# VectorE's stages in a hand-written order: the tile gate one tile behind its silu, five pauses, new rates

## The chip, the cores and the metric

The kernel runs on one core of a Trainium2 chip, in one launch. The metric is the device time of the whole program in microseconds. The chip's matrix engine is TensorE (PE in the rows), the others are VectorE (DVE), ScalarE (ACT), GpSimd (POOL) and SyncE (SP), which here only issues DMAs.

## What is computed

One layer over x[16, 512, 256], all float32, with 16 heads of 16:

```python
x = x + gated_deltanet(layernorm(x))     # scan over the first axis of x, 512 rows as batch
x = x + ffn(layernorm(x))
x = x + attention(layernorm(x))          # rms-normed q and k, rope, causal softmax
x = x + ffn(layernorm(x))

def _step(Sm, inputs):                   # gated deltanet, per head
    q_t, k_t, v_t, beta_t = inputs
    Sk = jnp.einsum('bhde,bhe->bhd', Sm, k_t)
    delta = v_t - Sk
    Sm = Sm + beta_t[..., None] * jnp.einsum('bhd,bhe->bhde', delta, k_t)
    o_t = jnp.einsum('bhde,bhe->bhd', Sm, q_t)

def ffn(x):                              # 16 experts, top 4 of each token, and a shared one
    scores = sigmoid(xt @ gate_w.T); idx = top_k(scores + gate_b, 4)
    w = 2.5 * scores[idx] / sum(scores[idx])
    h = silu(gate) * up                  # gate, up = split(xt @ w13_e.T); INTER = 128
    y = sum_e w_e * (h @ w2_e.T) + shared expert
```

The layer's first axis has length 16 and its second 512: the deltanet's scan runs over the 512 positions with the 16 as batch.

## The kernel before

**Two halves.** The first half is the deltanet with its FFN, in four quarters of 128 positions; the second is the softmax attention, in 16 blocks, with its FFN. The deltanet's state is a serial loop on VectorE: a step is five instructions (`step`, L1177 to L1189) in three parts, the first with three of them. Beside the steps of quarter q run the projections of quarter q + 1 (`project`), the attention rows of quarter q - 1 (`first_rows`, 16 of them: dots L917, four masks on VectorE L1213, values L928, four copies on ScalarE L1571, output projection L945, add on VectorE L1219), and the FFN of its four units (`heads`). Quarter 0 has only projections. The last quarter's rows and units come after the fourth scan.

**A unit of the FFN** (`head`, 512 tokens): statistics on VectorE, norm, transposes, logits, score on ScalarE and GpSimd, top 4 on VectorE (L1326), then twice for the shared expert up-projection, silu, gate on VectorE (L1357 or L1362), down-projection and residual add on VectorE (L1369). Units form ten groups. After a group's units its tokens are routed (`route`); `heads` then puts for each 128 tokens a scaling on GpSimd (`x_row`, L1764) and four indirect DMAs (`x_move`, L1774) that scatter them into buckets by expert. A group of four units has 80 tiles of 128 rows.

**A tile** (`tiles`) is one turn of a loop that handles several tiles at different lags: load of the rows (`t_in`, SyncE, L1885), load of the expert's weights (`t_weight`, SyncE, L1894, a register read ahead of it, three buffers), transposes (`t_turn`, L1104) and their copy (`t_turned`, L1661), up-projection (`t_up`, L1114), silu on ScalarE and gate on VectorE (`t_gate`: L1668 and L1442 in the first 12 units, L1670 with tanh and then L1132 and L1448 from unit 12 on), down-projection of the tile before (`t_down`, L1122) and copy and store of the one before that (`t_out`, L1676 and L1901). At every fourth tile TensorE reads four expert numbers into registers (L1097). When a group's tiles are done, `sums` puts four gathers (`y_in`, L1784) and four multiply-adds on VectorE (`y_sum`, L1460) for each 128 tokens.

**What sets the order.** `stages()` writes one list of stages. Every engine goes through that list in order and waits by semaphores; none leaves its own order. The parts above are generators that yield a cost (mostly `LIGHT` = 0.35 or more) between two stages. In the scans each part of a step gives every generator a credit, its rate: so rate and yields say how many parts of steps stand between two stages. `ROW_RATE` is for `first_rows`, `HEAD_RATE` for `heads`, `TILE_RATE` for `tiles`, `SUM_RATE` for `sums`, `PROJECT_RATE` for `project`. In the second half the yields count turns of the attention's loop, and the rates named do not act. Seven of the eight PSUM banks are shared by all: a list of free banks, first in, first out (`misc`), with the semaphore value by which the last user is done. Where it is empty a generator yields and tries again. The dots of attention (L990 for the maximum, L1008 for the weights) take one each; the maximum (L1291, VectorE) and the exponential (L1626, ScalarE) release them. The slots of silu (`sil`) and gate results (`hid`) are three each.

## Time and profile before

| what | value |
|---|---|
| median of 3 runs | 5786.71 us (5778.68 to 5789.56) |
| the profiled execution | 5785.18 us |
| its span in the trace | 5783.9 us |
| TensorE busy | 3664.9 us, 63% |
| VectorE busy | 3736.1 us, 65% |
| ScalarE busy | 2043.3 us, 35% |
| GpSimd busy | 1447.9 us, 25% |
| mean granted TensorE clock | 0.80 |

The page of the profile gives each engine's busy time and the costliest groups of instructions, with the idle time of their engine before them and what ended it. Cut by stages, the span has the scans of quarters 0 to 3 from 148 to 576, 589 to 1221, 1237 to 1923 and 1938 to 2585 us, and the rest to 5784 us. In the scans 1 to 3 the tiles come last: the gates run from 1033.3 to 1209.2 us in scan 1. In the second half eleven of the sixteen blocks of attention take 125 to 160 us.

The granted clock is given as a share of TensorE's 2.4 GHz; 0.5 is the lower level of 1.2 GHz.

### The profile page before, as it was taken

To read this page: it belongs to the slowest core of one execution; us is meant where nothing else is said; L and a number is where in the kernel's file an instruction comes from. 1 tells how busy PE (TensorE), PEld (TensorE's weight loads), DVE (VectorE), ACT (ScalarE), POOL (GpSimd) and SP (SyncE) were. 2 spreads that over 40 slices of the span, in tenths; PEclk is the share of its full clock that TensorE was granted. 3 is DMA by queue.
4 is the path that set the end of the run, shared out by engine and by line. 5 is a ranking of instruction groups with operands and counts; after the bars stand their busy time and mean duration, and the time that the engine had idled before them with its cause. 6 is when DMAs were issued, how large, how long until landed. Compare 5 with 4: busy or idle time off the path is not lost.

```text
span 5783.9 us, 84249 instructions
## 1 busy us (share of the span) xinstructions
PE 3664.9 (63%) x27412; PEld 2726.3 (47%) x27412; DVE 3736.1 (65%) x9655; ACT 2043.3 (35%) x5040; POOL 1447.9 (25%) x1737
## 2 busy tenths in 40 slices
PE   5330662765528554366558888876899589957864
PEld 4220542654416433354445655653666256634654
DVE  1999888578876788664256756663666366655423
ACT  4220221322214111130135655543665255634432
POOL 2110116023160322404241023025000720044334
PEclk8665776887759666696679998987999699987987
DMA  2320112753128420473243334323333333333577
GB/s 81 130 83 2 55 57 70 214 151 96 43 85 233 133 65 32 149 210 114 89 134 93 92 115 127 107 60 98 93 99 99 108 117 104 91 115 120 169 225 210
DMA packets 478735, 646.34 MB, mean 112 GB/s; under 512 B 73440, under 2 KB 337120, under 8 KB 478176
## 3 DMA queue, kind: packets, MB, share of 16 engines
q1 hardware_dynamic: 429152, 506.67, 29.2%
q0 software_dynamic: 49152, 134.28, 7.3%
q8 instruction: 227, 3.72, 0.3%
q14 instruction: 204, 1.67, 0.1%
HBM read 405.04 MB, written 235.67 MB: 111 GB/s over the span
## 4 chain that ended last, share of the span: by engine, by line
PE 31%; DVE 10%; issue 8%; ACT 3%; POOL 3%; DMA 2%; another core or an unknown queue 2%; SPq 1%; DVEq 0%; ACTq 0%; POOLq 0%
PE psum L1114 6%; PE psum L1122 3%; PE psum L1024 3%; PE psum L969 3%; PE psum L1008 2%; DVE psum L1291 2%; PE psum L1010 2%; PE psum L990 2%; PE psum L1104 1%; POOL xbuck L1774 1%; PE psum L979 1%; DVE acc L1460 1%; PE psum L1012 1%; PE psum L1045 1%
## 5 line engine op out<-in xcount | busy, mean ns | idle before, releaser
L1114 PE MATMUL psum<-xgT,w 128*128 128x128 f32 x5376 | 783.6, 292 | 118.4 <-ACT xgT L1661 54.9
L1784 POOL DMA_INDIRECT yg<-ybuck,words x512 | 522.9, 1021 | 1228.1 <-issue 700.7
L1114 PEld LDWEIGHTS psum<-xgT,w 128*128 128x128 f32 x5376 | 705.4, 203 | 187.4 <-issue 103.9
L1291 DVE CUSTOM_DVE_ANT_0 psum<-psum,region 128x128 f32<-128x128 f32 (+3 forms) x1024 | 475.6, 519 | 270.8 <-PE psum L990 233.5
L1626 ACT ACTIVATE region<-psum 128x512 f32<-128x512 f32 (+3 forms) x1024 | 412.9, 441 | 517.0 <-PE psum L1012 362.3
L1122 PE MATMUL psum<-w_w2T,hid 128*128 x1344 | 450.2, 419 | 182.3 <-DVE hid L1448 67.7
L1774 POOL DMA_INDIRECT xbuck<-srow,words x512 | 518.7, 1013 | 157.6 <-issue 129.5
L1661 ACT ACTIVATE xgT<-psum 128x256 f32<-128x256 f32 x672 | 256.7, 382 | 548.1 <-PE psum L1104 530.0
L1008 PE MATMUL psum<-region 128*128 128x512 bf16 (+3 forms) x1024 | 322.5, 322 | 184.7 <-DVE region L1291 105.4
L1104 PE MATMUL psum<-w_ident,xg 128*128 128x128 f32 x1344 | 273.7, 288 | 212.6 <-DMA xg<-xbuck 204.0
L1460 DVE SCALAR_TENSOR_TENSOR acc<-yg,words,acc 128x256 f32<-128x256 f32 x512 | 249.2, 487 | 244.5 <-DMA yg<-ybuck,words 140.5
L1132 DVE SCALAR_TENSOR_TENSOR sil<-sil,psum 128x128 f32<-128x128 f32 (+1 forms) x472 | 139.3, 295 | 391.0 <-ACT sil L1670 326.2
L1184 DVE TENSOR_TENSOR rec<-region 128x512 f32<-128x512 f32 x512 | 369.1, 721 | 11.2
L1697 POOL TENSOR_SCALAR small<-small 128x4 f32<-128x4 f32 (+1 forms) x80 | 29.4, 367 | 1379.1 <-DVE small L1145 1377.6
L1189 DVE TENSOR_TENSOR rec<-rec 128x512 f32<-128x512 f32 x512 | 362.6, 708 | 10.6
L1177 DVE TENSOR_TENSOR rec<-rec,region 128x512 f32<-128x512 f32 x512 | 358.5, 700 | 10.8
L1179 DVE TENSOR_REDUCE skb<-rec 128x32 f32<-128x512 f32 x512 | 351.2, 686 | 17.6
L1104 PEld LDWEIGHTS psum<-w_ident,xg 128*128 128x128 f32 x1344 | 199.3, 150 | 295.5 <-DMA xg<-xbuck 206.3
L1122 PEld LDWEIGHTS psum<-w_w2T,hid 128*128 128x128 f32 x1344 | 219.9, 201 | 230.0 <-issue 226.5
L859 PE MATMUL psum<-w_ident,xn 128*128 128x128 f32 x512 | 109.6, 353 | 310.5 <-ACT xn L1477 303.3
L1676 ACT ACTIVATE yrow<-psum 128x256 f32<-128x256 f32 x672 | 256.7, 382 | 99.8 <-DMA ybuck<-yrow 84.9
L990 PE MATMUL psum<-region 128*128 128x128 bf16 (+3 forms) x1024 | 259.0, 318 | 35.2 <-issue 15.7
(203 smaller groups left out, 7631.0 us busy)
## 6 DMA issues: line engine op xcount, KB each, us to landing
w<-in_w13T SPq DMA_DIRECT2D x672, 256.0 KB
xg<-xbuck SPq DMA_DIRECT2D x672, 128.0 KB
ybuck<-yrow SPq DMA_DIRECT2D x672, 128.0 KB
xbuck<-x SPq DMA_DIRECT2D x40, 512.0 KB, 4.9
qT_scratch<-region SPq DMA_DIRECT2D x32, 512.0 KB
region<-qT_scratch SPq DMA_DIRECT2D x64, 256.0 KB
x_scratch<-res SPq DMA_DIRECT2D x64, 256.0 KB
acc<-x_scratch SPq DMA_DIRECT2D x128, 128.0 KB
```

The source lines that it names most:

```text
L990: o = e.matmul(psum[:, mi, c:c + n], qT[:, h0 + i, qt * 128:n], kT[:, h0 + i, 0:n], start=True, stop=True, skip_group_check=True)
L1008: e.matmul(psum[:, mi, 0:n], kT[:, h, keys], qT[:, h, kt * 128:SEQ], start=True, stop=False, skip_group_check=True)
L1104: o = e.transpose(psum[:, mi, k * 128:(k + 1) * 128], xg[I % 5][:, k * 128:(k + 1) * 128], ident[:, :])
L1114: o = e.matmul(psum[:, mi, half], w13[I % 3][:, k, half], xgT[I % 2][:, k, :], start=(k == 0), stop=(k == 1), skip_group_check=True)
L1122: o = e.matmul(psum[:, mi, 0:D], hid[hi][:, 0:128], w2T[:, bass.ds(expert.pop(I), 1), :].rearrange("p a b -> p (a b)"), start=True, stop=True)
L1177: e.tensor_tensor(tk[:, :, :, :], S[:, :, :, :], kt, ALU.mult).then_inc(s["scan"], 1)
L1184: e.tensor_tensor(tk[:, :, :, :], bc(vo[:, :, t, :], 3, 16), kt, ALU.mult).then_inc(s["scan"], 1)
L1189: e.tensor_tensor(S[:, :, :, :], S[:, :, :, :], tk[:, :, :, :], ALU.add).then_inc(s["scan"], 1)
L1291: o = e.tensor_tensor_reduce(scores, scores, maskw[:, SEQ - n:SEQ], -1.0, BIG, ALU.add, ALU.min, mx[:, qt, h0 + i:h0 + i + 1])
L1626: e.activation(P[w % 8][:, 0:n], psum[:, mi, 0:n], ACT.Exp, scale=HD ** -0.5).then_inc(s["we"], 1)
L1774: e.indirect_dma_start(xbuck[g % 2], bass.IndirectOffsetOnAxis(ap=posu[g % 2][:, J - ROWS0[g], k:k + 1], axis=0), srow[J % 2], None).then_ ...
L1784: e.indirect_dma_start(yg[y % 5], None, ybuck[g % 2][0:TILES_OF[g] * 128, :], bass.IndirectOffsetOnAxis(ap=posu[g % 2][:, J - ROWS0[g], k: ...
```

## The change

`tiles` splits the stage `t_gate`. The silu stays where it was, as a stage `t_act` of its own on ScalarE; VectorE's gate is put one turn of the loop later, and the down-projection and the store one turn later too, so a group takes n + 9 turns. `pause` adds three yields in a unit before the top 4, each gate and each residual add, for units below 12. In `project` two yields more stand between the root and the reciprocal. In `first_rows` there are four yields instead of two between the dots and the masks, and between the output projection and the add. Rates of rows, units and sums and the cost of a scatter stage rise. For the groups below unit 12 a cost of 5.0 stands behind the scatter and one of 2.0 ahead of the sums. The instructions themselves are the same; the engines' lines are 16 higher in the new file (L1442 becomes L1458, L1219 becomes L1235).

```diff
--- before.py
+++ after.py
@@ -36,8 +36,8 @@
 TANH = 12
 
 LIGHT = 0.35
-ROW_RATE, HEAD_RATE, TILE_RATE, SUM_RATE, PROJECT_RATE = 0.45, 0.6, 0.8, 0.3, 0.2
-SCATTER = 1.3
+ROW_RATE, HEAD_RATE, TILE_RATE, SUM_RATE, PROJECT_RATE = 0.7, 0.9, 0.8, 0.4, 0.2
+SCATTER, PAUSE = 2.2, 3
 PHASE_RATE = {LIGHT: 0.32, 1: 0.32, 2: 0.2, 3: 0.04, 4: 0.3}
 
 
@@ -128,6 +128,11 @@
     ra, rb, comb, xo = Slots([0, 1]), Slots([0]), Slots([0, 1]), Slots([0, 1])
     qkl, oT, wts = Slots([0, 1]), Slots([0, 1]), Slots([0, 1, 2, 3])
     nth = Counter()
+
+    def pause(b):
+
+        for _ in range(PAUSE if b < TANH else 0):
+            yield LIGHT
 
     def normed(src, ready, n, slots, keep=None):
 
@@ -216,6 +221,8 @@
             yield LIGHT
             put("p_root", k)
             yield LIGHT
+            yield LIGHT
+            yield LIGHT
             put("p_norm", k)
             yield LIGHT
             for i in range(4):
@@ -248,8 +255,8 @@
             nth["adot"] += 1
             t_dot = nth["adot"]
             put("a_dots", qi, t_ql, banks)
-            yield LIGHT
-            yield LIGHT
+            for _ in range(4):
+                yield LIGHT
             parts = []
             for a in range(4):
                 pi, pf = yield from wts.take()
@@ -274,8 +281,8 @@
             ow = nth["ow"]
             put("o_proj", nth["aout"], ti, mi, mf)
             oT.give(ti, "ow", ow)
-            yield LIGHT
-            yield LIGHT
+            for _ in range(4):
+                yield LIGHT
             nth["oadd"] += 1
             put("o_add", ow, r, n, j, mi, oi)
             misc.give(mi, "oadd", nth["oadd"])
@@ -433,6 +440,7 @@
         ri, rf = yield from rout.take()
         put("g_score", b, mi, rf)
         misc.give(mi, "gth", b + 1)
+        yield from pause(b)
         yield LIGHT
         put("g_top", b)
         yield LIGHT
@@ -448,6 +456,7 @@
             yield LIGHT
             si, sf = yield from sil.take()
             put("g_act", z, mi, si, sf)
+            yield from pause(b)
             yield LIGHT
             hi, hf = yield from hid.take()
             put("g_gate", z, mi, si, hi, hf)
@@ -457,6 +466,7 @@
             mi, mf = yield from misc.take()
             put("g_down", z, hi, mi, mf)
             hid.give(hi, "gdn", z + 1)
+            yield from pause(b)
             yield LIGHT
             put("g_res", z, mi)
             misc.give(mi, "gres", z + 1)
@@ -517,40 +527,44 @@
                 if J % 4 == 3:
                     scattered.add(J // 4)
                 yield SCATTER if J < 48 else LIGHT
+            if g < GROUP_OF[TANH]:
+                yield 5.0
             filled.add(g)
 
     def tiles():
         for g in range(NG):
             while g not in filled:
                 yield LIGHT
-            n, bank, hidden = TILES_OF[g], {}, {}
-            for i in range(n + 8):
+            n, bank, gates, hidden = TILES_OF[g], {}, {}, {}
+            for i in range(n + 9):
                 I = TILE0[g] + i
                 on = lambda lag: 0 <= i - lag < n
                 if on(5):
                     put("t_turned", I - 5, bank[I - 5])
                     misc.give(bank[I - 5], "xe", I - 4)
-                if on(8):
-                    put("t_out", g, I - 8, bank[I - 8])
-                    misc.give(bank[I - 8], "yo", I - 7)
+                if on(9):
+                    put("t_out", g, I - 9, bank[I - 9])
+                    misc.give(bank[I - 9], "yo", I - 8)
                 if on(6):
                     bank[I - 6], mf = yield from misc.take()
                     put("t_up", I - 6, bank[I - 6], mf)
                 yield 0.5
                 if on(6):
-                    si, sf = yield from sil.take()
-                    hidden[I - 6], hf = yield from hid.take()
-                    put("t_gate", I - 6, bank[I - 6], si, sf, hidden[I - 6], hf)
-                    sil.give(si, "tg", 2 * (I - 6) + 2)
-                    misc.give(bank[I - 6], "tg", 2 * (I - 6) + 2)
+                    gates[I - 6], sf = yield from sil.take()
+                    put("t_act", I - 6, bank[I - 6], gates[I - 6], sf)
+                if on(7):
+                    hidden[I - 7], hf = yield from hid.take()
+                    put("t_gate", I - 7, bank[I - 7], gates[I - 7], hidden[I - 7], hf)
+                    sil.give(gates[I - 7], "tg", 2 * (I - 7) + 2)
+                    misc.give(bank[I - 7], "tg", 2 * (I - 7) + 2)
                 if on(0):
                     put("t_in", g, I)
                 if on(3):
                     put("t_weight", g, I - 3)
-                if on(7):
-                    bank[I - 7], mf = yield from misc.take()
-                    put("t_down", I - 7, hidden[I - 7], bank[I - 7], mf)
-                    hid.give(hidden[I - 7], "f2", I - 6)
+                if on(8):
+                    bank[I - 8], mf = yield from misc.take()
+                    put("t_down", I - 8, hidden[I - 8], bank[I - 8], mf)
+                    hid.give(hidden[I - 8], "f2", I - 7)
                 if on(4):
                     bank[I - 4], mf = yield from misc.take()
                     put("t_turn", I - 4, bank[I - 4], mf)
@@ -563,6 +577,8 @@
                 yield LIGHT
             yield LIGHT
             yield LIGHT
+            if g < GROUP_OF[TANH]:
+                yield 2.0
             for J in range(ROWS0[g], ROWS0[g + 1]):
                 put("y_in", g, J)
                 yield LIGHT
@@ -1435,7 +1451,7 @@
                 dv.wait_ge(s["rv"], c + 2)
                 e.tensor_reduce(ck[g % 2][:, four, :], eq, AX.X, ALU.add).then_inc(s["rv"], 1)
             elif name == "t_gate":
-                I, mi, si, sf, hi, hf = u
+                I, mi, si, hi, hf = u
                 dv.wait_ge(s["t1"], I + 1)
                 if I < TILE0[GROUP_OF[TANH]]:
                     dv.wait_ge(s[hf[0]], hf[1])
@@ -1660,8 +1676,8 @@
                 ac.wait_ge(s["f1"], max(I - 1, 0))
                 e.activation(xgT[I % 2], psum[:, mi, 0:256].rearrange("p (k t) -> p k t", k=2),
                              ACT.Copy).then_inc(s["xe"], 1)
-            elif name == "t_gate":
-                I, mi, si, sf, hi, hf = u
+            elif name == "t_act":
+                I, mi, si, sf = u
                 ac.wait_ge(s["f1"], I + 1)
                 ac.wait_ge(s[sf[0]], sf[1])
                 if I < TILE0[GROUP_OF[TANH]]:
```

VectorE in scan 1, from the last mask of the first attention row (L1213, in the change L1229) to the add of that row (L1219, in the change L1235); rec is the scan's state and products. Before:

```order
L1213 TENSOR_TENSOR region<-psum,region 128x512
L1189 TENSOR_TENSOR rec<-rec 128x512
L1177 TENSOR_TENSOR rec<-rec,region 128x512
L1179 TENSOR_REDUCE skb<-rec 128x32
L1181 TENSOR_TENSOR region<-region,skb 128x2x16
L1184 TENSOR_TENSOR rec<-region 128x512
L1189 TENSOR_TENSOR rec<-rec 128x512
L1177 TENSOR_TENSOR rec<-rec,region 128x512
L1179 TENSOR_REDUCE skb<-rec 128x32
L1181 TENSOR_TENSOR region<-region,skb 128x2x16
L1184 TENSOR_TENSOR rec<-region 128x512
L1219 TENSOR_TENSOR x_0<-psum,region 128x256
```

And now:

```order
L1229 TENSOR_TENSOR region<-psum,region 128x512 x2
L1200 TENSOR_TENSOR rec<-region 128x512
L1205 TENSOR_TENSOR rec<-rec 128x512
L1193 TENSOR_TENSOR rec<-rec,region 128x512
L1195 TENSOR_REDUCE skb<-rec 128x32
L1197 TENSOR_TENSOR region<-region,skb 128x2x16
L1200 TENSOR_TENSOR rec<-region 128x512
L1205 TENSOR_TENSOR rec<-rec 128x512
L1235 TENSOR_TENSOR x_0<-psum,region 128x256
```

The last two masks stand together now, and between them and the add stand seven instructions of steps where ten stood.

TensorE in the ninth block of attention, early in a group of four heads' dots (L1008 to L1012 the dots for the weights and L990 those for the maxima; in the change L1024 to L1028 and L1006), with the semaphores that a row waits for: s_mx a maximum of VectorE, s_we an exponential of ScalarE, s_xe and s_yo a tile's copies. Before:

```order
L1008 MATMUL psum<-region 128x512 [waits s_xe]
L1010 MATMUL psum<-region,w_attn 128x512
L1012 MATMUL psum<-identb,maskbb 128x128
L990 MATMUL psum<-region 128x256 [waits s_yo]
L990 MATMUL psum<-region 128x256
L1008 MATMUL psum<-region 128x512 [waits s_we]
L1010 MATMUL psum<-region,w_attn 128x512
L1012 MATMUL psum<-identb,maskbb 128x128
L990 MATMUL psum<-region 128x384 [waits s_mx]
L1008 MATMUL psum<-region 128x384 [waits s_we]
```

And now:

```order
L1006 MATMUL psum<-region 128x256
L1024 MATMUL psum<-region 128x512 [waits s_mx]
L1026 MATMUL psum<-region,w_attn 128x512
L1028 MATMUL psum<-identb,maskbb 128x128
L1006 MATMUL psum<-region 128x384 [waits s_we]
L1138 ISA [waits s_mx]
L1138 MATMUL psum<-w_w2T,hid 128x256
L1120 MATMUL psum<-w_ident,xg 128x128 [waits s_we,s_xg1]
L1120 MATMUL psum<-w_ident,xg 128x128
L1024 MATMUL psum<-region 128x384 [waits s_mx]
```

Before, the dots for the weights get a bank that a tile's copy or an exponential released, and those for the maxima one of a tile's copy or a maximum; now the dots for the weights get the bank of a maximum, because the up-projection of a tile still holds one, and a tile's down-projection and transposes stand between them.

## Rows read from the trace of the kernel before

**Rows 1.** Windows: stretch, length, busy (instructions) of each engine, clock, DMA share, GB/s.

```profile
589.00:905.00 316.00, 197.12 (x1595) 150.31 (x1588) 273.84 (x577) 80.47 (x202) 49.43 (x79) 0.75 0.16 49
...
1028.00:1209.00 181.00, 144.13 (x958) 122.86 (x956) 110.90 (x242) 79.92 (x239) 0.00 (x0) 0.96 0.80 229
...
4135.00:4265.00 130.00, 116.64 (x924) 84.92 (x925) 86.68 (x298) 80.44 (x191) 4.60 (x13) 0.97 0.32 94
```

**Rows 2.** VectorE's waits, whole run, then second half: total us, times, longest.

```profile
DVE sil L1132 <- ACT sil L1670: 326.2, 202, 21.3
...
DVE hid L1442 <- issue: 127.9, 115, 2.1
...
DVE hid L1442 <- ACT sil L1668: 102.1, 74, 20.3
...
DVE rout L1326 <- POOL rout L1752: 49.7, 12, 6.1
...
DVE x L1219 <- PE psum L945: 28.3, 24, 4.2
DVE scale L1156 <- POOL scale L1717: 26.9, 4, 13.6
...
DVE res L1369 <- PE psum L1064: 20.3, 26, 2.2
...
DVE hid L1357 <- ACT sil L1653: 9.8, 5, 5.3
...
DVE res L1369 <- PE psum L1064: 8.8, 12, 2.2
```

**Rows 3.** Waits at the first tile gates of three scans; GpSimd's scaled rows in scan 1.

```profile
DVE hid L1442 <- ACT sil L1668: 20.5, 5, 16.1
...
DVE hid L1442 <- ACT sil L1668: 16.0, 4, 13.8
...
DVE hid L1442 <- ACT sil L1668: 24.0, 5, 20.3
...
L1764 POOL TENSOR_SCALAR srow<-x,stq x16: 552/1090/1118, 907.0 to 1018.3; 128x256 f32<-128x256 f32 x16
```

**Rows 4.** The first instruction of a step where nothing else runs: durations, first and last start.

```profile
L1177 DVE TENSOR_TENSOR rec<-rec,region x19: 691/692/693, 2318.1 to 2375.9; 128x512 f32<-128x512 f32 x19
```

**Rows 5.** Timeline of SyncE in the tile stretch: start, us, instruction.

```profile
1100.17 0.34 SPq L1894 DMA_DIRECT2D w<-in_w13T  x1
1100.56 0.43 SPq L1901 DMA_DIRECT2D ybuck<-yrow  x1
1101.03 0.43 SPq L1885 DMA_DIRECT2D xg<-xbuck  x1
1102.34 0.34 SPq L1894 DMA_DIRECT2D w<-in_w13T  x1
...
1104.59 0.34 SPq L1894 DMA_DIRECT2D w<-in_w13T  x1
```

**Rows 6.** Timeline of one attention row in scan 2, from its last masks.

```profile
1316.64 1.28 DVE L1213 TENSOR_TENSOR region<-psum,region 128x512 f32<-128x512 f32 x2
...
1317.98 1.91 PE L928 MATMUL psum<-region,x 128*16 128x128 f32 x32 [5.87 <-DVE region L1213]
...
1320.46 3.33 PE L869 MATMUL psum<-xnT,w_attn 128*128 128x256 f32 x8
...
1323.63 1.89 PE L945 MATMUL psum<-w_attn,region 128*128 128x256 f32 x8
```

**Rows 7.** TensorE's waits for a finished gate at the down-projection, second half.

```profile
PE psum L1122 <- DVE hid L1448: 67.7, 44, 3.0
```

**Rows 8.** Maximum and exponential in the block: busy us, mean ns, idle before.

```profile
L1291 DVE CUSTOM_DVE_ANT_0 psum<-psum,region 128x128 f32<-128x128 f32 (+3 forms) x64 | 29.6, 520 | 9.9 <-PE psum L990 9.8
...
L1626 ACT ACTIVATE region<-psum 128x128 f32<-128x128 f32 (+3 forms) x66 | 26.1, 439 | 15.7 <-PE psum L1012 14.4
```

## Prediction

> **What bounds the kernel now.** I read the granted clock and the page's slices first, then windows cut at the stages, then VectorE's waits, then single stretches in time. The scans of quarters 1 to 3 (589 to 2585 us) are one chain each: attention rows and units beside the steps, the scatter, 80 expert tiles, the rest of the steps. In the rows' stretch VectorE is busy 274 of 316 us and TensorE 197; in the tile stretch VectorE is busy 111 of 181 and TensorE 144 at almost full clock [rows 1]. In the second half (from 2585 us) a block of attention with tiles has TensorE busy 116.6 of 130 us [rows 1], so there TensorE's idle time, 13.4 us, is all that there is to win.
>
> VectorE's waits [rows 2] name what the change aims at: 230 us at the tile gate of the scans (L1442), 326 at that of the second half (L1132), 49.7 at the top-4 of a unit (L1326), 26.9 at the scale (L1156), 9.8 and 20.3 at a unit's gate and residual (8.8 of the latter in the second half), 28.3 at the row's add (L1219). All engines run their lists in order, so I ask of each whether the wait is the end of a chain or only its place.
>
> **The tile gate.** In the scans the first gate after each scatter waits 16.1, 13.8 and 20.3 us [rows 3]: GpSimd needs 111 us from first row to last [rows 3], and the tiles can't begin sooner. In the order the distance from the routing's index to the first gate grows from 26.1 to 31.3 steps (mean of the three scans). A step alone lasts (2375.9 - 2318.1) / 18 = 3.21 us [rows 4], so 16.7 us more of other work stand there: it covers 16.1 and 13.8 wholly and 16.7 of 20.3. **-47 us.** This comes from rows and units that are packed into 54 steps, where they took 65, and costs below what that packing costs.
>
> The other gates. VectorE waits 0.75 us a tile on average there, but who paces the tiles? SyncE issues the weights of one tile at 1100.17, 1102.34 and 1104.59 us [rows 5]: 2.17 and 2.25 us a tile, with the store of a result and the load of the next rows in between, and register reads that the rows don't count; it hardly rests. 80 tiles need 174 us even at the faster of the two, and the stretch has 181 [rows 1]. A gate one tile later takes nothing from SyncE: VectorE runs ahead and then waits for the same tile. So 0 for this term; at best 7 us in each scan, -21, and I exclude a loss, since a gate never stands before its silu. Read off the wait rows alone, the term would be 230 - 50 = -180. The Trainium skill (Perfetto Trace Analysis, What "DMA-bound" means) says that a window is bound by the DMA sequencer when the issuing engine's track is solid DMA slices. By that rule the term is 0, by the wait rows -180; SyncE's rows agree with the rule.
>
> **Pauses in units (quarters 0 to 2's 12 units).** Three more yields before the top-4, the gate and the residual, at a rate of 0.9 where it was 0.6. Gate and residual waits in the scans are 9.8 + (20.3 - 8.8) = 21.3 us [rows 2]; VectorE's own work from up-projection to gate grows from 1.4 to 2.6 us, from gate to residual from 1.5 to 2.4 (here and below: means over the scans, VectorE's instructions between the two places of the order times their durations in the trace, which make 3.0 us of a step's five). **-18.** The top-4 is another matter: its chain starts at the unit's statistics, and from there to the top-4 VectorE has 8.6 us of work where it had 10.3, because the faster rate outweighs the pause. 12 x 1.7 = +20 at worst, 0 if the waits of other stages in between fill it; **+8.** The scale's reciprocal gets 6.6 us of cover for 2.9; it waits behind GpSimd's scatter, 22.0 of the 26.9 us: between -22 and 0, **-7** for 2 x 3.7.
>
> **Rows of attention.** Rate 0.45 to 0.7, with two yields more before the masks and before the add. The masks' cover stays, 2.2 and 2.1 us. But from the last mask to the row's add VectorE has 5.7 us of work on average where it had 7.5: the first place shown above. What has to happen in that time: in the row at 1316 us the last mask ends at 1317.9, the values start at 1318.0, a projection of 3.3 us from 1320.5 stands ahead of what follows, and the output projection ends at 1325.5 [rows 6]: 7.6 us. 48 rows x (7.5 - 5.7) = +86 if all of it becomes waiting; 0, or even -28 (all that is waited there now), if masks that follow closer together free TensorE earlier. While VectorE waits at the add, TensorE gets on with the next row's dots, so part returns. I take a third, **+30.** Five yields more at 0.9 and two credits before the sums of the scans stand behind a finished scatter and finished tiles; three or four sums move ahead of a quarter's end and cost there what they save behind it: 0 (between -8 and +8).
>
> **Second half.** Rates and pauses don't act there (pauses only below unit 12, the sums' and scatter's extra waits too). What acts is the later gate, 432 times. VectorE's 326 us at the gate are mostly time it has: TensorE waits for a finished gate 67.7 us at the down-projection (44 times) [rows 7], part of it behind the four register reads that precede every fourth tile. Down still stands one turn behind the gate, so that slack doesn't grow; what goes is VectorE's blockage, and with it some late maxima. At best -68; a third, **-23**, is my choice.
>
> The price is a PSUM bank. The up-projection's bank is now held a whole turn longer, of seven that are shared first in, first out. Counting in the two orders how many stages of TensorE stand between the release of a bank and its next use, 48 of some 1,720 dots of attention stood at one or none, now 421: the second place above shows dots that now wait for a bank released later in the list. A maximum lasts 520 ns, an exponential 439 [rows 8]. 373 takes that wait for one of those more give +179 at most, and 0 if it is done in time; VectorE is busy for 87 of 130 us [rows 1], so mostly it should be. **+23.**
>
> Sum: -47 + 0 - 18 + 8 - 7 + 30 - 23 + 23 = -34 us on the profiled execution's 5785.2 (span 5783.9), which is 1.5 under the median of the three runs; on the median, 5753 us. A run of this kernel repeats within 0.2% (12 us); less I call the same.
>
> **Rivals.**
> 1. The banks decide (slower). If half of the 373 takes wait one maximum or exponential (0.48 us), that is +90 where I have +23, and TensorE's 13 idle us of a block become 20; the later gate then gives nothing, since VectorE is waited for more, not less. Sum: -34 + 67 + 23 = +56, 5843 us. With the gate's -23 kept, the sign turns once some 120 of the takes wait (57 / 0.48). For: the blocks are TensorE's, 90% busy. Against: VectorE and ScalarE have a third of their time free. The Trainium skill (Perfetto Trace Analysis, Optimization Strategy) reads the same gap repeated on the engine that should be full as a sign of too little PSUM for the next tile, and asks (Matmul Optimizations) that all 8 banks be used. By it this rival holds; no row of the kernel before shows such waits in a block with tiles. 0.24.
> 2. The rows' chain decides: add +86 and top-4 +20 in full. Sum -34 + 56 + 12 = +34, 5821 us. For: the 7.6 us of one row; against: the masks stand closer. 0.09.
> 3. Nothing measurable: the scan's chain of scatter and SyncE-paced tiles starts as late as before since the rows take their old time, and the second half is even. About 5787. 0.11.
> 4. VectorE's blockage is worth more: the second half gets its -68 and no bank waits, rows cost nothing. Sum -34 - 45 - 23 - 30 = -132, 5655 us. For: 326 us of waits; against: 13 us idle in a block. 0.14.
> That the change doesn't do what it says I exclude for the gate, not for the top-4.
>
> **Numbers.** My own case has 0.42; its terms put it between 5710 and 5790, so a tenth of it is within 0.2%. Faster: 0.37 + 0.14 = 0.51, and 0.01 of rival 3. Same: 0.05 + 0.10 = 0.15. Slower: 0.33. The range from 5645 to 5850 takes in the points of all cases and leaves the tails out.
>
> **What would show it.** The first gates wait under 5 us in scans 1 and 2. Tiles stay at 2.2 us and gate waits in that stretch at two thirds or more. The scatter starts 20 to 30 us earlier in its scan. L1219 (then L1235) waits more than 28 us. The blocks of 130 us stay within 4 us; if they grow by 6 or more with waits at the dots for maxima or exponentials, rival 1 holds. I am wrong if the tile stretch shrinks below 174 us, or if the rows' stretch doesn't get shorter.

## The result, and the profile after

The changed kernel takes 5858.9 us (median of 7 runs, 5841.1 to 5865.8) against 5784.8 for the kernel before: ratio 1.0130, 95% interval 1.0113 to 1.0146, so 1.3% or 75 us slower. The profiled execution has a span of 5846.2 us, 62 more than that of before, at nearly the same mean clock (0.806 and 0.800).

I cut each scan at four instructions: its first step, GpSimd's first scaled row (the scatter), the first and the last tile gate on VectorE, and the first instruction of its last step. Each cell gives us and the steps whose first instruction lies in the stretch (the last step is counted behind the last gate), worked out from the start times in the trace.

| scan | kernel | rows and units | scatter | tiles | behind the last gate |
|---|---|---|---|---|---|
| 1 | before | 318.1 / 66 | 126.3 / 26 | 175.9 / 33 | 7.9 / 3 |
| 1 | after | 313.9 / 55 | 131.7 / 32 | 175.5 / 33 | 31.9 / 8 |
| 2 | before | 371.9 / 66 | 129.2 / 26 | 174.9 / 33 | 6.4 / 3 |
| 2 | after | 344.0 / 55 | 130.8 / 32 | 176.8 / 33 | 31.9 / 8 |
| 3 | before | 349.4 / 66 | 111.4 / 26 | 175.8 / 33 | 7.2 / 3 |
| 3 | after | 335.6 / 55 | 113.0 / 32 | 174.2 / 33 | 31.8 / 8 |

Over three scans the rows' stretch gives 46 us back, the scatter costs 8 to 9 and the end 74: +37. The 16 attention blocks (first to last exponential) go from 2367.6 to 2406.3 us, +39; the stretch between scans and blocks gives 11 back and the tail costs 1. That makes 65 to 66; ahead of the first scan and between the scans the changed kernel is 3 us quicker in all, which leaves the 62.

The windows of the changed kernel, cut like [rows 1] and with the end of scan 1 added: stretch, length, busy us (instructions) of each engine, clock, DMA share, GB/s.

```profile
587.00:901.00 314.00, 189.69 (x1562) 147.06 (x1558) 247.07 (x535) 73.77 (x188) 48.15 (x76) 0.75 0.15 47
1032.00:1208.00 176.00, 139.12 (x947) 117.53 (x946) 112.17 (x243) 78.39 (x237) 0.00 (x0) 0.99 0.82 232
1208.00:1240.00 32.00, 0.69 (x2) 0.30 (x2) 29.59 (x55) 0.77 (x2) 20.09 (x18) 0.56 0.36 111
```

The first row has 27 us less of VectorE's work than before and is only 2 us shorter. The third is new: VectorE is busy for 29.6 of 32 us and TensorE for 0.7. No work of TensorE lies beside those steps, and GpSimd's 20 us are the gathers of sums. Before, the stretch had 3 steps and no sum; now it has 8 steps and the 16 adds of four sums. Five steps at 3.21 us [rows 4] and 16 adds at 0.487 us are 24 us, and it grew by 24 to 25. In the tiles' row VectorE has 64 us idle: the same steps would have had cover there.

VectorE's waits in the changed kernel, whole run (engine, line, waited for: us in total, times, longest):

```profile
DVE psum L1307 <- PE psum L1006: 232.6, 162, 12.0
DVE region L1327 <- PE psum L1049: 214.1, 64, 21.7
...
DVE sil L1148 <- ACT sil L1686: 111.8, 69, 5.2
...
DVE hid L1458 <- issue: 106.7, 98, 2.6
...
DVE hid L1458 <- ACT sil L1684: 82.2, 90, 4.7
DVE x L1235 <- PE psum L961: 73.6, 38, 4.9
DVE rout L1342 <- POOL rout L1768: 68.8, 12, 7.3
...
DVE scale L1172 <- POOL scale L1733: 26.7, 4, 10.9
```

Against [rows 2]: the second half's tile gate waits for 111.8 us and no longer 326.2, and not a microsecond of that shows in the time. The scans' gate keeps 189 of its 230. The longest of those is now 4.7 us where it was 20.3, so the first gates do find the cover that I had counted. The row's add waits 73.6 for 28.3, the top-4 68.8 for 49.7, and the scale is unchanged.

TensorE's waits in the second half of the changed kernel, at a tile's down- (L1138) and up-projection (L1130) and a block's dots (L1006):

```profile
PE psum L1138 <- DVE hid L1464: 59.4, 32, 4.6
...
PE psum L1130 <- DMA w<-in_w13T: 42.2, 32, 10.8
...
PE psum L1006 <- DVE region L1307: 32.0, 21, 9.8
...
PE psum L1130 <- DVE region L1307: 10.7, 16, 2.7
...
PE psum L1130 <- DVE hid L1464: 9.9, 8, 2.7
```

The wait for a finished gate [rows 7] hardly moves (67.7 to 59.4). The up-projection does not read a maximum's or a gate's result; what it waits for there is their PSUM bank. For a maximum that was 1.6 us before, 3 times; for a gate 1.4 us, 5 times. The largest growth of all TensorE's waits in this half is at another one of the up-projection, that for its tile's weights. Before it was:

```profile
PE psum L1114 <- DMA w<-in_w13T: 14.4, 7, 10.6
```

I had no term for it.

### The profile page after: what moved, and what is told of

The parts are those of the page before. It is cut to its first block, busy times and chain, and to the rows that moved or that the text cites. A ratio compares the mean times of both kernels' runs of the same rounds, so it can differ in the third digit from the quotient of the medians.

```text
span 5846.2 us, 84562 instructions
## 1 busy us (share of the span) xinstructions
PE 3652.4 (62%) x27412; PEld 2704.6 (46%) x27412; DVE 3735.7 (64%) x9655; ACT 2039.4 (35%) x5038; POOL 1452.6 (25%) x1737
## 4 chain that ended last, share of the span: by engine, by line
PE 28%; DVE 9%; issue 9%; DMA 4%; POOL 3%; ACT 2%; SPq 2%; another core or an unknown queue 1%; DVEq 0%; ACTq 0%; POOLq 0%
PE psum L1130 5%; PE psum L1040 3%; PE psum L985 2%; PE psum L1138 2%; PE psum L1024 2%; PE psum L1006 2%; PE psum L1026 2%; POOL xbuck L1790 2%; DVE psum L1307 2%; DMA w<-in_w13T 2%; DVE acc L1476 1%; PE psum L1120 1%; PE psum L995 1%; PE psum L1061 1%
## 5 line engine op out<-in xcount | busy, mean ns | idle before, releaser
L1130 PE MATMUL psum<-xgT,w 128*128 128x128 f32 x5376 | 784.0, 292 | 157.6 <-DMA w<-in_w13T 76.4
L1130 PEld LDWEIGHTS psum<-xgT,w 128*128 128x128 f32 x5376 | 703.3, 203 | 229.9 <-issue 144.8
L1138 PE MATMUL psum<-w_w2T,hid 128*128 x1344 | 442.8, 414 | 165.1 <-DVE hid L1464 59.4
L1476 DVE SCALAR_TENSOR_TENSOR acc<-yg,words,acc 128x256 f32<-128x256 f32 x512 | 249.5, 487 | 312.8 <-DMA yg<-ybuck,words 157.4
L1024 PE MATMUL psum<-region 128*128 128x512 bf16 (+3 forms) x1024 | 321.4, 321 | 172.1 <-DVE region L1307 86.3
L1138 PEld LDWEIGHTS psum<-w_w2T,hid 128*128 128x128 f32 x1344 | 217.7, 199 | 215.4 <-issue 211.2
L1006 PE MATMUL psum<-region 128*128 128x128 bf16 (+3 forms) x1024 | 260.7, 317 | 67.4 <-DVE region L1307 32.0
L875 PEld LDWEIGHTS psum<-w_ident,xn 128*128 128x128 f32 x512 | 76.8, 180 | 422.9 <-ACT xn L1493 374.9
```

The source lines that it names most:

```text
L1006: o = e.matmul(psum[:, mi, c:c + n], qT[:, h0 + i, qt * 128:n], kT[:, h0 + i, 0:n], start=True, stop=True, skip_group_check=True)
L1024: e.matmul(psum[:, mi, 0:n], kT[:, h, keys], qT[:, h, kt * 128:SEQ], start=True, stop=False, skip_group_check=True)
L1130: o = e.matmul(psum[:, mi, half], w13[I % 3][:, k, half], xgT[I % 2][:, k, :], start=(k == 0), stop=(k == 1), skip_group_check=True)
L1138: o = e.matmul(psum[:, mi, 0:D], hid[hi][:, 0:128], w2T[:, bass.ds(expert.pop(I), 1), :].rearrange("p a b -> p (a b)"), start=True, stop=True)
```

## The experiments

All ratios are to the kernel before, in runs on the same chip, with 95% intervals. The chips differ: the kernel before had medians of 5783.7, 5817.3, 5818.4 and 5781.6 us beside the four groups of runs below. So totals are compared by ratio, and the blocks of attention are best compared on one chip. In every profile the scans' stretches can be set side by side (the last run shows how well).

**The lag alone.** Both kernels below have the split of ScalarE's and VectorE's stage of a tile as in the change, and the rest as before; the lag is on in the second half or in the scans.

```diff
-            for i in range(n + 8):
+            late = 0 if g < GROUP_OF[TANH] else 1      # the second run: 1 if ... else 0
+            for i in range(n + 8 + late):
...
-                if on(6):
+                if on(6 + late):
                     put("t_gate", ...)
```

> The kernel before with the tile gate one turn later in the second half alone; every rate, pause and scatter spacing as before. Theory A (the lag holds a PSUM bank a turn longer, and this costs TensorE time in the attention blocks): the second half is 30 to 45 us longer (5405 to 5445 us for the end of the last exponential), the program 5815 to 5830 us. Theory B (the second half's loss comes from the pauses and rates, which shift what each block's tiles meet): within 10 us of the kernel before, and the loss stays with the experiment that leaves the lag out.

Measured: 5816.5 us, 1.0063 (1.0046 to 1.0079). Scans as before within about 3 us each; blocks 2404.1 us, against 2367.6 before and 2370.9 in the run without the lag on the same chip. The second half's whole loss is the lag's.

> The kernel before with the tile gate one turn later in the scans alone. By my reading of the two profiles the tile stretches keep their 179 to 181 us, since SyncE's weight issues pace them. Theory A: the first gate's wait goes (27, 17 and 3 us before) but the steps behind it wait elsewhere, so 5775 to 5787 us. Theory B (the last tile's chain now ends one turn later in the order, so the quarter ends later): 5790 to 5805 us. The term on record would give about 5740 us.

Measured: 5798.0 us, 1.0026 (1.0016 to 1.0036): Theory B's number, but not by its reason. The stretch behind the last gate is shorter, not longer (6.4, 4.8 and 6.4 us). Among the scans' stretches only the second scan's rows grow by much, by 10 us. The first gates still wait 15.3, 12.3 and 19.4 us, where they waited 16.1, 13.8 and 20.3 [rows 3] (not the 27, 17 and 3 of the expectation): a turn is 0.4 of a step, too little to cover anything. The profile is 14 us longer than that of before: 6 in the scans, 12 in the blocks (2379.9 us, 9 more than in the next run, on the same chip), and some 5 less elsewhere. The second half has no lag here, but its list is not that of before either: a scan's loop of one turn more moves 59 of the 432 later tiles to another place among the dots. Why that costs anything is not settled.

**Everything but the lag,** and then without the two credits as well.

> The changed kernel with the gate back beside its silu everywhere: new rates, pauses, scatter spacing and the two credits alone. Theory A: the scans' loss of 34 us stays whole, the second half's 39 us goes, 5810 to 5825 us. Theory B (the second half's loss is the pauses' and rates'): 5850 us or more. If the lag were the whole loss: 5785 us.

Measured: 5812.2 us, 1.0050 (1.0036 to 1.0064). Blocks 2370.9 us, as before; the scans have the losses of the changed kernel (33 to 34 us behind each last gate, for 9 steps). The three parts (lag in the second half, lag in the scans, everything but the lag) cost 0.63, 0.26 and 0.50%; that adds up to 1.39%, and together they measured 1.30%.

```diff
-            if g < GROUP_OF[TANH]:
-                yield 5.0
...
-            if g < GROUP_OF[TANH]:
-                yield 2.0
...
-ROW_RATE, HEAD_RATE, TILE_RATE, SUM_RATE, PROJECT_RATE = 0.7, 0.9, 0.8, 0.4, 0.2
+ROW_RATE, HEAD_RATE, TILE_RATE, SUM_RATE, PROJECT_RATE = 0.7, 0.9, 0.8, 0.3, 0.2
```

> As the run before it (no lag), and also without the 5.0 and 2.0 of credit behind the scatter and before the sums, and with SUM_RATE back at 0.3. Theory A1 (the scans' loss is the work pushed behind the last gate, 48, 52 and 35 us from last gate to the quarter's end against 27, 25 and 11 before): the scans lose under 10 us against before, 5785 to 5800 us. Theory A2 (the loss is the attention rows packed tighter, whose mask and add now wait for 112 us in all against 58): it keeps 25 us or more of the loss, 5805 to 5820 us.

Measured: 5835.6 us, 1.0090 (1.0075 to 1.0105). Both theories miss: without the credits the kernel is 0.40% slower than with them, so the credits had paid. Without them the scatter has 29 steps for 31, the end 11 for 9, and each end takes 42 to 43 us for 33 to 34. The first gates wait 8.5, 8.2 and 13.7 us again. Two steps of a scan that leave the wait ahead of the first gate for the end cost 8 to 9 us at the end.

**The bank alone.** In both kernels the list of stages is that of before, stage by stage. In the first, only the bank of a tile's first product goes to its next user one turn later, in the second half alone (in the code `used` keeps the bank until then); in the second, a bank is simply withheld.

```diff
                     put("t_gate", ...)
-                    misc.give(bank[I - 6], "tg", ...)
+                    if g < GROUP_OF[TANH]:
+                        misc.give(bank[I - 6], "tg", ...)
+                    used[I - 6] = bank[I - 6]
+                if g >= GROUP_OF[TANH] and on(7):
+                    misc.give(used[I - 7], "tg", 2 * (I - 7) + 2)
```

> The kernel before, with the gate beside its silu, but in the second half the PSUM bank of a tile's first product is handed to its next user one turn later in the order (nothing else waits for longer than before). Theory A (the second half's 37 us come from banks reused at once, my first rival): at least 20 us of them come back, 5803 us or more. Theory C (they come from the gate's own place, late in VectorE's queue behind the attention's work): within 8 us of the kernel before, 5776 to 5792 us.

Measured: 1.0069 (1.0053 to 1.0085), 5857.9 beside 5817.3: +40 us without any gate being moved. TensorE's waits there in the second half, up-projection L1130, down-projection L1138, dots L1006:

```profile
PE psum L1130 <- DMA w<-in_w13T: 33.2, 32, 4.2
...
PE psum L1130 <- DVE region L1307: 13.3, 24, 2.4
PE psum L1006 <- DVE region L1307: 12.9, 14, 2.1
PE psum L1138 <- DVE region L1297: 12.6, 5, 3.2
```

In the kernel before the last three are 1.6, 6.3 and 0.8 us; in another run on this chip, whose second half has the list and the banks' early uses of before (ROW_RATE 0.62, below), 1.8, 8.8 and 0.8. Where a bank is wanted as soon as a stage of attention lets go of it, TensorE stands behind VectorE: 27 us more than in that run. The wait for weights is 33.2 us for 14.4 before and 15.5 in that other run. SyncE's list is the same in all three; why the weights come late was not taken apart. Counted in its list, 439 dots of attention get a bank whose release stands at most one stage of TensorE earlier, where the kernel before has 48 and the changed one some 420. Its blocks take 2428.6 us, 26 more than in that other run (2402.9).

```diff
+    kept, _ = bank()
     put("second_setup")
```

> The kernel before with one of the seven shared PSUM banks withheld from the start of the second half on: the price of a bank by itself. Theory A: a bank is worth as much as the lag cost, 5805 to 5850 us. Theory C: banks have slack there, under 5800 us.

Measured: 1.0075 (1.0059 to 1.0090), +42 us. A turn's delay of one bank costs as much as having a bank less. The two are nearly one experiment: here 444 dots get such an early bank.

**Where the steps stand.** Both kernels start from the one without the lag. One spreads the tiles over more steps, the other leaves more steps among the rows.

```diff
-ROW_RATE, HEAD_RATE, TILE_RATE, SUM_RATE, PROJECT_RATE = 0.7, 0.9, 0.8, 0.4, 0.2
+ROW_RATE, HEAD_RATE, TILE_RATE, SUM_RATE, PROJECT_RATE = 0.7, 0.9, 0.69, 0.4, 0.2    # first kernel
+ROW_RATE, HEAD_RATE, TILE_RATE, SUM_RATE, PROJECT_RATE = 0.62, 0.9, 0.8, 0.4, 0.2    # second kernel
```

> The changed kernel without the lag, and with TILE_RATE at 0.69 for 0.8, so that a scan's 80 tiles have 38 steps between them for 33, and 3 to 4 steps are left after the last gate for 9. Theory S (steps under the tiles are free, since SyncE paces the tiles and VectorE is busy for 111 us of 179; steps after the last gate are paid in full, 34 us for 9 with VectorE busy for 31): the tile stretch keeps 175 to 180 us, the end falls to about 8 us, and the three scans give back 60 to 75 us: 5737 to 5755 us, faster than the kernel before. Theory D (the added steps lengthen the tile stretch by their VectorE time, 5 x 3.3 us a scan): 5785 to 5800 us.

Measured: 1.0041 (1.0024 to 1.0059), where Theory S wanted a faster kernel and Theory D at most 1.003. The tiles and the end came out as Theory S has it: 38 steps under the tiles in 177.4, 175.5 and 180.4 us, the end 7 to 8 us. But only the first scan got shorter (658 to 632 us). In the second and third the rows' stretch grew by 25 and 23 us, with 16 sums among the rows for 11: the four that had stood behind the last gate and the one behind the last step. The adds of the sums in the second scan's rows, without the lag, then with the tiles spread (busy us, mean ns, idle before):

```profile
L1478 DVE SCALAR_TENSOR_TENSOR acc<-yg,words,acc 128x256 f32<-128x256 f32 x44 | 21.3, 485 | 3.8 <-issue 0.3
```

```profile
L1478 DVE SCALAR_TENSOR_TENSOR acc<-yg,words,acc 128x256 f32<-128x256 f32 x64 | 31.6, 494 | 10.8 <-DMA yg<-ybuck,words 4.6 <-DMA acc<-x_scratch 1.5 <-DVE acc L1478 0.5
```

Twenty adds are 10 us of work and 7 of waits for gathered rows: 17 of the 25.

> The changed kernel without the lag, and with ROW_RATE at 0.62 for 0.7: 61 to 62 steps lie among the attention rows for 55, and 3 are left after the last gate for 9; the tiles as they were. Theory S: the end falls from 33 to about 7 us, and the rows, which the extra steps cost little because their time is the chain's, grow by under 2 us a step: 5760 to 5785 us. Theory D (a step costs its 3.3 us wherever it stands): the rows grow by 20 us a scan, 5805 to 5815 us.

Measured: 0.9993 (0.9983 to 1.0002), the kernel before's time again and Theory S's range: 33 us less than without the change of rate, by the ratios. Rows 325.8, 361.6 and 353.1 us with 62, 62 and 61 steps; the end 4.8, 4.8 and 6.4. Set against the kernel with spread tiles, which has its sums in the same places, six to seven more steps among the rows cost 13 us in the first scan, -4 in the second and 1 in the third.

**The pauses alone.** All pauses out (that behind o_proj like the one behind a_dots), the rates lowered so that the steps keep the places of the kernel without the lag.

```diff
-ROW_RATE, HEAD_RATE, TILE_RATE, SUM_RATE, PROJECT_RATE = 0.7, 0.9, 0.8, 0.4, 0.2
-SCATTER, PAUSE = 2.2, 3
+ROW_RATE, HEAD_RATE, TILE_RATE, SUM_RATE, PROJECT_RATE = 0.54, 0.72, 0.8, 0.4, 0.2
+SCATTER, PAUSE = 1.76, 0
...
             put("p_root", k)
             yield LIGHT
-            yield LIGHT
-            yield LIGHT
...
             put("a_dots", qi, t_ql, banks)
-            for _ in range(4):
+            for _ in range(2):
```

> The changed kernel without the lag and without any of the five pauses, with the rates lowered (ROW_RATE 0.54, HEAD_RATE 0.72, SCATTER 1.76) so that the steps keep their places: 55 among the rows, 31 in the scatter, 33 under the tiles, 9 behind. Theory S (only the steps' places count, the pauses buy nothing): the same as with the pauses, ratio 1.004 to 1.007. Theory P (the pauses buy what the prediction gave them, 18 to 25 us, and the steps lose more): 1.008 to 1.011. Theory Q (the pauses themselves cost): 1.002 or less.

Measured: 1.0077 (1.0063 to 1.0091), between S and P. The steps lie as in the kernel with the pauses (55, 31, 33 and 9). Rows 321.0, 357.5 and 334.1 us where they had 314.1, 340.2 and 328.8 with the pauses; the scatter is 4 us shorter twice. The pauses, together with the rates that go with them, are worth 0.27%, some 16 us (4 to 28 by the intervals). And with neither pauses nor sums in play, scan 1 has 55 steps in 321.0 us where the kernel before has 66 in 318.1 (320.9 in its second profile): eleven steps fewer made the rows no shorter at all.

**The tiles' pace.** The kernel before, the scans' output stores moved from SyncE to ScalarE; then with the lag in the scans on top.

```diff
                 e.activation(yrow[I % 2], ...).then_inc(s["yo"], 1)
+                if g < GROUP_OF[TANH]:
+                    ac.wait_ge(s["yo"], I + 1)
+                    if g >= 2:
+                        ac.wait_ge(s["ysum"], 4 * ROWS0[g - 1])
+                    e.dma_start(ybuck[g % 2][...], yrow[I % 2]).then_inc(s[f"yr{I % 2}"], 16)
```

> The kernel before, with the store of a tile's output in the scans issued by ScalarE for SyncE, which is left with two issues a tile for three. Theory S (SyncE's issues pace the tiles at 2.2 us, as the prediction has it): the tile stretch falls from 176 to 150 to 165 us (TensorE is busy for 141 of it), in each of three scans, 5730 to 5765 us. Theory W (the weights' transfers themselves pace them, the DMA engines being busy for 0.80 of the stretch): within 5 us a scan, 5775 to 5795 us.

Measured: 0.9930 (0.9916 to 0.9944), 41 us faster. The tile stretches are 160.1, 160.0 and 162.8 us for 175.9, 174.9 and 175.8. TensorE there, with the waits before each group:

```profile
L1126 PE MATMUL psum<-xgT,w 128*128 128x128 f32 x618 | 82.2, 276 | 1.1 <-issue 0.9
L1134 PE MATMUL psum<-w_w2T,hid 128*128 x154 | 51.2, 414 | 21.0 <-DVE hid L1454 13.1 <-issue 7.7
```

SyncE did pace the tiles: in the kernel before it waits 22 of the stretch's 176 us, here 50 of 160, all of them for TensorE. Its DMA issues alone did not fill it: they are 93 of the 176 us, and loads of registers 36. The store took its wait for the copy along, 15.5 of the 22 us; what the issue and what that wait is worth was not separated.

> As the run before it, and with the tile gate one turn later in the scans. If SyncE's pace was what made the lag worth nothing, the lag is now worth 5 to 20 us a scan: at least 15 us below the run before it. If not, it costs what it cost alone, about 15 us above the run before it.

Measured: 0.9944 (0.9928 to 0.9959). Tiles 163.0, 161.9 and 161.9 us: the lag gives nothing even with SyncE out of the way, and its cost (0.14%) is within what the intervals allow. Of the 20 us between the two profiles, both of this chip, the scans have 1 and the blocks 9 (2402.8 for 2393.5), as in the run with the lag in the scans alone.

**Sums under the tiles,** alone and with the stores moved.

```diff
             yield LIGHT
+            while g < 2 and g + 1 not in filled:
+                yield LIGHT
             for J in range(ROWS0[g], ROWS0[g + 1]):
                 put("y_in", g, J)
```

> The kernel before, with the first and second quarters' 16 sums each moved out of the next scan's attention rows to stand among its tiles. Theory M (a sum among the rows costs what the last profiles suggest: the rows of the second and third scans are 54 and 31 us longer than the first's, which has none, and 5 sums moved there cost 23 to 25 us): the rows of those scans fall to 320 to 330 us; the tiles have VectorE idle for 65 us of 176 but DMA engines busy for 0.80 of it, so they take 0 to 25 us more each: 5700 to 5770 us in all. Theory N (the later scans' rows are long for another reason, or the tiles pay the whole price): 5780 us or more.

Measured: 0.9960 (0.9946 to 0.9973). The ratio is in Theory M's range (5700 to 5770 us of some 5785), the rows are not in its 320 to 330: 343.3 and 309.1 us in scans 2 and 3, for 371.9 and 349.4. The tiles take 201.5 and 199.9, for 175. The window of that stretch in scan 2:

```profile
1712.00:1914.00 202.00, 149.21 (x945) 126.66 (x946) 138.63 (x307) 77.65 (x235) 65.28 (x55) 0.93 0.86 258
```

> The kernel before with the sums moved among the next scan's tiles and the stores issued by ScalarE. If the tiles with sums are bound by VectorE (busy 124 of 176 us there) or the sums' own waits, the store's 16 us come off on top: ratio 0.988 to 0.990. If they are bound by what the DMA engines move (224 to 231 GB/s in both), the second and third scans gain nothing from the store: 0.992 to 0.995.

Measured: 0.9909 (0.9894 to 0.9924), between the two. Tiles of scans 2 and 3: 193.2 and 199.1 us, so of the store's 16 us only 8 and 1 are left there. In the window above TensorE is busy 149 of 202 us, VectorE 139, and the DMA engines move 258 GB/s; what binds this stretch was not taken apart.

**The best parts together:** no lag, ROW_RATE 0.62, the stores by ScalarE.

> Two results put together: the changed kernel without the lag and with ROW_RATE 0.62 (ratio 0.9993 to the kernel before), and the scans' output stores issued by ScalarE (ratio 0.9930 on the kernel before). If they stand in different stretches and add: 0.992 to 0.993. If the pauses help once the tiles are shorter: 0.990 or less.

Measured: 5722.9 us, 0.9903 (0.9887 to 0.9918), 1% faster than the kernel before and by the ratios 2.2% faster than the changed one. The product of the two parts would be 0.992, which the intervals don't tell from this. Its tile stretch in scan 1:

```profile
1041.00:1204.00 163.00, 138.11 (x946) 119.36 (x944) 111.61 (x246) 75.26 (x237) 0.00 (x0) 0.99 0.84 249
```

**The kernel before once more.**

> The kernel before, unchanged, for its stretches on this chip: if only the attention blocks differ between chips, the scans are 628, 682 and 644 us within 3 us and the blocks 2368 to 2400 us.

Measured: 5791.9 us in one run. Scans 631, 683 and 646 us, blocks 2372.8: both profiles of the kernel before agree within 3 us a scan and 5 in the blocks. On the chips of the second and third group, where the kernel before is 33 us slower, blocks of 2402.9, 2393.5 and 2396.1 us were seen in three kernels whose second half has the list of before (ROW_RATE 0.62, stores by ScalarE, sums under the tiles); that most of the 33 us lie there is argued from this, not shown.

## Why the prediction was wrong

The sum had -34 us and the kernel has +62 in its profile. By its own terms:

- **First gates, -47.** The waits went as forecast, from 50.2 us to 2.0, 1.1 and 4.7 [rows 3], and six more steps lie in a scatter that grew by 5, 2 and 2 us. The cause is the credits and the scatter's spacing: the gate's lag alone left these waits (15.3, 12.3, 19.4 us). But a wait filled with steps is only a gain if the steps come from a place where they were paid for.
- **Rows, +30, and the end of a scan, 0 (between -8 and +8): the step that failed.** I counted eleven steps less among the rows as cover lost at the add, and took "three or four sums move ahead of a quarter's end" as all that happened behind the last gate. Eleven steps left the rows; six went to the scatter and five behind the last gate, and four sums with them. Those cost 24 to 26 us a scan, 74 in all; in scan 1 the sums are 8 of the 24 and the steps 16, and my term had only the sums. What the steps' leaving saved is small: in scan 1 nothing without pauses (321.0 for 318.1 us), and 13 us for seven steps with them (312.8 for 325.8). That the row's chain, and not VectorE, sets that stretch is argued from this. The 46 us that the rows did give back can be followed from kernel to kernel: 27 with the steps taken out and no pauses, all of them in the two scans whose rows go from 15 sums to 11 at the same time, 29 with the pauses, and 10 lost again with the lag. That the 27 are the sums' is argued from five sums being worth 23 to 25 us a scan where they were moved back. The add's wait did grow, by 45 us, inside the bounds I gave, but by the above it was a wait of the chain and not a loss by itself.
- **Unit pauses -18, top-4 +8, scale -7.** All pauses together, those of the rows included, are worth some 16 us; how they share it was not tested. Gate and residual waits in the scans fell from 21.3 to 9.1 us, the top-4's rose by 19, near the +20 that I had at worst. The scale's term was 0.
- **Other tile gates, 0.** Right: the issuing engine was the bound. With one issue of three moved off SyncE the stretch fell from 176 to 160 us; with the gate a tile later it did not move, before or after that. The sign that the Trainium skill gives (Perfetto Trace Analysis, What "DMA-bound" means), a track of solid DMA slices, was not there, though I wrote that the rows agree: DMA slices are 93 of SyncE's 176 us, and with the register loads and the rest it is taken for 137.
- **Second half: gate -23, banks +23.** This is the second place where the sum failed. The gate's place is worth nothing that shows: the lag whole costs 0.63%, the bank's delay without it 0.69%. The bank explains the whole loss, and by the intervals the gate's place can be worth 17 us at most, less than the 23. The bank's price was mis-sized: 40 us over 391 more early takes is 0.10 us each, where the sum took 0.06 and my first rival 0.24. It is not all waits for maxima and exponentials, as the sum had it: with the bank late, TensorE waits 27 us more at the three places shown and 18 us more for weights than the run on the same chip with the list of before. That rival had the price's cause and the sign. The Trainium skill (Perfetto Trace Analysis, Optimization Strategy) says that a gap repeated on the engine that should be full can mean too little PSUM for the next tile; this case agrees, since with a bank withheld the kernel lost 42 us. The test I had set, 6 us or more a block, was too coarse: the blocks of 124 to 136 us changed by -3 to +7.
- **The lag in the scans** was to cost nothing and costs 0.26%. In both pairs of runs most of it lies in the second half, 9 us on the same chip, where the list of stages shifts with it. The rest, and the reason, are open.

Of the signs I had named, the first gates and the tiles' pace came out as stated; the scatter starts 4, 28 and 14 us earlier, for 20 to 30; the add waits 73.6 us, over 28. I had named no row and no sign for what stands behind the last gate.

## What to carry to other kernels

Where a serial recurrence is laid beside other work, the total number of its steps is fixed, so count them by stretch before and after, and the other work of the same engine with them. Each stretch is set either by the steps or by something else, and here a change paid only where steps moved from the first kind to the second. A wait on the busiest-looking engine is not a loss if nobody waits for that engine; before separating a producer and its consumer in the order, ask what buffer is held for longer, because its next user pays even if the data would be early.

## What was not expected of the hardware

A store issued by ScalarE, with a wait for its own copy ahead of it, takes 0.33 us of that engine's own order, which the busy time (76.5 of 166 us in the tile stretch) leaves out; the silu behind it starts some 0.46 us later, 27.5 us over the stretch. ScalarE had the room: the stretch is 16 us shorter, with 249 GB/s moved for 229.
